# The output stores of a recurrent/expert layer move from GpSimd's DMA queues to SyncE's

**Profiler page.** How to read it: one execution, slowest core, us unless ns; L and a number is a source line. 1 busy time by engine, 2 the same in 40 slices (tenths; PEclk the granted TensorE clock), 3 DMA queues, 4 the chain that set the end, 5 groups by cost and what they waited for, 6 DMA issues and landing times.

```text
span 8011.8 us, 103724 instructions; the slowest of 8 cores (7993.3 to 8011.8 us)
## 1 busy us (share of the span) xinstructions
PE 7539.6 (94%) x34444; PEld 3420.8 (43%) x35136; DVE 4823.5 (60%) x7154; ACT 2532.5 (32%) x4087; POOL 201.7 (3%) x386
## 2 busy tenths in 40 slices
PE   6999999999799999999979999999997999999997
PEld 3444444444344444444434444444443444444443
DVE  4556663576655666367665566636757555666664
ACT  4223331333422333233252223324325222233331
POOL 0000000000000000000000000000000000000000
PEclk9999999999899999999989999999999999999999
DMA  5666667666322222222222222222212222222222
GB/s 101 144 141 151 144 140 158 151 135 151 98 74 70 79 74 75 77 73 72 77 89 77 74 72 75 74 77 75 72 67 84 82 74 74 75 72 74 72 77 88
DMA packets 215783, 743.10 MB, mean 93 GB/s; under 512 B 24624, under 2 KB 24624, under 8 KB 215136
## 3 DMA queue, kind: packets, MB, share of 16 engines
q1 hardware_dynamic: 165888, 570.50, 20.7%
q0 software_dynamic: 49376, 165.92, 12.7%
HBM read 730.04 MB, written 155.19 MB: 110 GB/s over the span
## 4 chain that ended last, share of the span: by engine, by line
PE 79%; DVE 10%; issue 6%; DMA 2%; ACT 2%; DVEq 0%; POOL 0%; ACTq 0%; POOLq 0%; SPq 0%
PE ps_gate L667 28%; PE ps_up L678 28%; PE ps_up L754 11%; PE ps_dn L754 10%; DVE sbuf L500 5%; DVE acc L725 2%; DMA wd<-dT 1%; DVE tsb L692 1%; PE ps_dn L436 1%; DVE ysl L505 0%; ACT abuf L798 0%; DVE carry L511 0%; DMA xb<-x 0%; ACT dtbf L448 0%; DVEq L126 0%
## 5 line engine op out<-in xcount | busy, mean ns | idle before, releaser
L667 PE MATMUL ps_gate<-xnT,wgub 128*128 128x512 bf16 x11052 | 2649.5, 380 | 51.8 <-DVE tsb L692 40.3
L678 PE MATMUL ps_up<-xnT,wgub 128*128 128x512 bf16 x11028 | 2647.9, 380 | 28.9 <-DVE acc L725 16.8
L687 ACT ACTIVATE tsb<-ps_gate 128x512 f32<-128x512 f32 x1408 | 840.6, 597 | 4311.0 <-PE ps_gate L667 4225.1
L692 DVE SCALAR_TENSOR_TENSOR tsb<-tsb,ps_gate 128x512 f32<-128x512 f32 x1408 | 962.9, 684 | 1324.8 <-ACT tsb L687 1225.9
L667 PEld LDWEIGHTS ps_gate<-xnT,wgub 128*128 128x128 bf16 x11264 | 1101.7, 98 | 1378.2 <-issue 66.6
L678 PEld LDWEIGHTS ps_up<-xnT,wgub 128*128 128x128 bf16 x11264 | 1103.9, 98 | 1353.9 <-issue 31.7
L754 PE MATMUL ps_up<-wd,act 128*128 128x512 bf16 x5528 | 1307.3, 379 | 136.2 <-DVE acc L725 114.7
L754 PE MATMUL ps_dn<-wd,act 128*128 128x512 bf16 x5504 | 1310.1, 381 | 58.1 <-DMA wd<-dT 35.6
L699 DVE SCALAR_TENSOR_TENSOR act<-tsb,ps_up 128x512 bf16<-128x512 f32 x1408 | 969.1, 688 | 375.4 <-PE ps_up L678 258.6
L725 DVE SCALAR_TENSOR_TENSOR acc<-ps_dn,wtok,acc 128x512 f32<-128x512 f32 x448 | 325.4, 747 | 1009.4 <-PE ps_dn L754 979.3
L486 ACT ACTIVATE bbuf<-du,cb 128x512 f32<-128x512 f32 x1024 | 731.0, 714 | 608.9 <-DVE sbuf L500 584.5
(11 more groups left out here) (78 smaller groups left out, 1194.2 us busy)
## 6 DMA issues: line engine op xcount, KB each, us to landing
wgub<-wgubf SPq DMA_DIRECT2D x528, 512.0 KB, 3.5
wd<-dbf SPq DMA_DIRECT2D x192, 512.0 KB, 3.6
wgub<-wgu POOLq DMA_DIRECT2D x176, 512.0 KB, 7.4
wgubf<-wgub SPq DMA_DIRECT2D x176, 512.0 KB, 6.0
wd<-dbf SPq DMA_DIRECT2D x96, 384.0 KB, 4.0
wd<-dT POOLq DMA_DIRECT2D x64, 512.0 KB, 7.7
dbf<-wd SPq DMA_DIRECT2D x64, 512.0 KB, 4.8
xres<-x SPq DMA_DIRECT2D x64, 256.0 KB, 3.1
```

What stands on the lines that cost most here:

```text
L667: last = e.matmul(GROT[ri][:], wgu[seq % NWB][:, kk, 0:128], xnT[:, kk, CH * c:CH * (c + 1)], start=(kk == 0), stop=(kk == G - 1))
L678: last = e.matmul(UROT[ri][:], wgu[seq % NWB][:, kk, 128:256], xnT[:, kk, CH * c:CH * (c + 1)], start=(kk == 0), stop=(kk == G - 1))
L687: lambda e, it=it, c=c, ri=ri: e.activation(out=tsb[(it * NCH + c) % 2][:], in_=GROT[ri][:], func=AF.Tanh, scale=0.5))
L692: lambda e, it=it, c=c, ri=ri: e.scalar_tensor_tensor(out=tsb[(it * NCH + c) % 2][:], in0=tsb[(it * NCH + c) % 2][:], scalar=1.0, in1=GROT ...
```

**Starting point.**

| what | value |
|---|---|
| time, lower of two runs | 8015.16 us |
| profiled execution, time / span | 8013.31 / 8011.8 us |
| spans of the eight cores | 7993.3 to 8011.8 us |
| mean granted TensorE clock | 0.987 to 0.989 |
| PE busy | 7539.6 us, 94% of the span |
| DVE busy | 4823.5 us, 60% |
| ACT busy | 2532.5 us, 32% |
| POOL busy | 201.7 us, 3% |
| stores of the output | 64 of 256 KB, issued by GpSimd |
| loads of `xres` | 64 of 256 KB, issued by SyncE |

**Reference program.**

```python
xn = layernorm(x)                                   # x: 16 x 2048 x 1024, f32
# recurrent part: per channel h, 16 states n, scanned over 2048 steps
dt = softplus(einsum('bth,gh->btg', xn, W_dt) + b_dt)
state = exp(dt*A) * state + dt*A * B_mat * xn[..., None]
s = einsum('bhn,hn->bh', state, C_mat) + D_vec * xn
# expert part: one shared and seven routed experts, two chosen per token
expert(h, g, u, d) = einsum('...i,hi->...h', silu(h @ g.T) * (h @ u.T), d)   # I = 2816
f = expert(xn, sg, su, sd) + sum_e w[..., e] * expert(xn, rg[e], ru[e], rd[e])
out = x + s * silu(f)
```

**Patch.** The store of an output tile is issued by SyncE under a queue name of its own (`sd0`) instead of by GpSimd under one of six names in turn. The other DMAs that SyncE issues go in turn over four names (`sd1` to `sd4`) instead of five. The place of the store in the program is the same: behind the addition of its tile, ahead of the load of the next tile's `xres`.

```diff
     def sd_queue(self):
         self._sd_rr += 1
-        return "sd%d" % (self._sd_rr % self.NSD)
+        return "sd%d" % (1 + self._sd_rr % (self.NSD - 1))
+
+    def out_queue(self):
+        return "sd0"
...
-        p.op(p.gd_queue(), [ksv], [("outdma", u, i, hh)],
+        p.op(p.out_queue(), [ksv], [("outdma", u, i, hh)],
              lambda e, i=i, hh=hh, sv=sv, xrow0=xrow0: e.dma_start(
                  out=out_hbm[xrow0:xrow0 + 128, HH * hh:HH * (hh + 1)],
                  in_=sv[:, 0:HH]))
```

**Outcome.** Change in run time: +1.0%.

The change made the kernel a little slower: the ratio of its times to those of before is 1.0103, with a 95% interval of 1.0065 to 1.014. The undisturbed times are 8065.66 (the profiled execution), 8081.31, 8084.07 and 8124.02 us, against 8009.63 to 8016.61 us before. The mean span of the cores, over all executions, gives the same: 8053.5 us after (13 dies) against 8001.5 us before (19 dies).

A forecast was written before the change was run, and what follows sets the result against it. The prediction took TensorE to bound the kernel, but not at the three unit starts and in the last expert's down projection, where the change acts. Its terms, 79 - 14 + 21 = +86 us (1.1%), gave 8100 us, range 8045 to 8150 us.

The forecast's parts named there:

- The main cause: Unit starts and last down projection: the store, ahead of the next load, waits for its addition; the load loses its lead.
- the size of the loop at the unit starts: Three unit starts: 4.8 us a tile instead of 3.05, 15 x 1.75 = 26 us each, 79 us in all.
- The 4.8: Unit starts, per tile: addition 0.70 us, store issue 0.33, load 3.1, wake-up 0.15, load following a store 0.5.
- The wait behind the last tiles: First gate/up tile at unit starts: last store lands in about 3 us instead of 7.70, giving back 14 us over three.
- The end: Last down projection: second half's weights wait behind the eighth addition's store, 14 us; the other half adds 7 x 0.96 = 7 us.
- The way past 2%: Load lands twice as slowly behind the store, 6.2 us: starts cost 196 us, end about 57, 8266 us; slower by over 2% 0.06.
- the two side claims: SyncE's four load names instead of five should cost nothing; GpSimd's released time is on no path.

**Where the prediction held and which of its steps failed.**

**The main cause was the one forecast.** The store of an output tile now stands in SyncE's program ahead of the next tile's load of `xres` and waits for its own addition, so the load loses its lead, and every addition waits for a load that was issued behind the previous one. VectorE's wait for these loads rose from 0.4 to 117.5 us, and the span by 52 us. With the load put ahead of the store, and all else as in the change, the step between additions fell back from 4.35 to 3.20 us and the span from 8057.4 to 8002.1 us on the same core; with the stores left on GpSimd and only the load's lead taken away (one buffer for the loads instead of two), the kernel took 1.0047 times as long as before (interval 1.0029 to 1.0065).

**The step that failed is the size of the loop at the unit starts.** The sum put the step between additions at 3.05 us before and 4.8 us after, so 15 steps in three starts at 79 us. Measured, the steps are 3.20 and 4.43 us on the slowest cores, and they cost 55.6 us (199.4 against 143.8 us). Both ends were wrong. The 3.05 came from a miscount: the addition at 2130.40 us is the fifteenth of the start, and the sixteenth follows at 2132.66 us, so 45.68 us are 14 steps, not 15, and the mean step is 47.94/15 = 3.20 us. The rows of the kernel before (timeline of unit 1's start):

```profile
2132.66 0.69 DVE L815 TENSOR_TENSOR tsb<-tsb,xres 128x512 f32<-128x512 f32 x1 [0.17 <-DVE tsb L809]
...
2139.48 0.60 ACT L687 ACTIVATE tsb<-ps_gate 128x512 f32<-128x512 f32 x1 [10.40 <-DMA out<-tsb]
...
2141.01 3.57 PE L667 MATMUL ps_gate<-xnT,wgub 128*128 128x512 bf16 x8 [12.79 <-DVE tsb L692]
```

The 4.8 held an estimated 0.5 us for a load that follows a store on the same queue, which no run shows: the load lands in 3.1 us in the median behind the store, as it did before. It also held an estimated 0.15 us for wake-up; in a turn of the loop after the change the addition (0.70 us), the issue of the store (0.34) and the load to its landing (2.92) leave 0.25 of 4.21 us for the hand-overs.

**The wait behind the last tiles was put on the wrong store.** The prediction let the first gate/up tile wait for the last store of a start, which would land in 3 us instead of 7.70: 14 us back over three starts. Before, that tile waited for the fifteenth store, whose staging tile its tanh writes; the sixteenth addition was on no path. After, the fifteenth store lands in about 2 us, while VectorE still waits for the load of the sixteenth tile, and TensorE is held by the sixteenth addition. From the sixteenth addition to the first matmul that had to wait, the three starts took 22.5 us before and 4.3 us after, so 18.2 us came back, and TensorE began the next expert 37.4 us later in them instead of 55.6. That 14 lies near 18.2 is in part luck. With the load put ahead of the store, where the steps are as short as before, the early release stood alone: the three starts were 14.8 us shorter than in the kernel before.

**The end had the right mechanism and came out smaller.** It was put at +21 us: 14 for the second half's weights, which now wait for the eighth store, and 7 for the second half's steps. On the slowest core the ninth addition came 13.6 us later, measured from the first, and the seven steps of the second half took 3.4 us more. The agreement of the 14 is in part luck: the first seven steps took 33.7 us on that core, as forecast (7 x 4.8), but 30.2 to 32.5 us on the other seven. Not forecast were the 3.0 us that the last store saves: from the last addition's start to the end of the kernel it is now 3.3 us instead of 6.3. That makes +14.0 us in all.

**The sum and the forecast.** So 79 - 14 + 21 = 86 us were 55.6 - 18.2 + 14.0 = 51.4 us on the slowest cores, and 52.0 us in the mean over cores. The forecast time, 8100 us, and its range of 8045 to 8150 us hold the runs of 8065.66 to 8124.02 us, but that the ratio of the timed runs, 1.0103, lies so near the forecast 1.1% is in part chance: it rests on the slowest cores of three runs.

**The way past 2% did not come.** It asked for loads that land twice as slowly behind a store; their median stayed at 3.1 us. And the two side claims held: four names instead of five changed nothing (1.0, interval 0.9988 to 1.0013), and GpSimd's released time bought nothing that the account shows, since the kernel outside the starts and the end differs by 1.1 us in the mean of eight cores.

The Trainium skill, Perfetto Trace Analysis, section DMA Optimizations, suggests that it may make sense to give the inputs to one issuing engine and the outputs to another. These runs agree with it where the store came ahead of the next load (+52 us), and limit it where the load was put ahead of the store on the same engine: no slower than the kernel before, 7.0 us under it in the mean over cores. The Trainium skill, DMA: Bandwidth & Descriptors, section Anatomy of one DMA — SWDGE (gpsimd) path, says that a DMA's semaphore wait happens on the issuing sequencer before dispatch. The section describes GpSimd's path; the rows of SyncE here agree with it, since the load is issued 0.38 us behind a store that had waited for its addition.

**What to carry to other kernels.**

Before moving a DMA to another engine's instruction queue, list what is issued behind it there: if it waits for a result, everything behind it waits too, prefetches above all, and their buffers no longer help. Put the loads for later tiles ahead of the store in the program; here that took the whole cost at the unit starts away. Weights that the next stage needs should by the same argument stand ahead of the store too (not tried here: with the loads alone put ahead, the last down projection's second half still began 9.4 us later than before). When a store's wait is taken off a path, look at what the waiting engine does next: here it was an addition that stood ahead in VectorE's program. When steps are counted from a trace, count the rows between the two ends; here an end that was one row too early cost 0.15 us a step in 45 steps.

**What the runs showed of the hardware that was not expected.**

- A load of 256 KB issued about 0.4 us behind a store of 256 KB by the same engine landed in 3.1 us in the median, as the loads of the kernel before did. Its issue held SyncE longer: 0.43 us in the median instead of 0.33.
- The stores landed in 2.2 us (2.0 to 2.9) from SyncE and in 3.4 us (2.3 to 7.7) from GpSimd. This is not the queue alone: from SyncE with a load issued just ahead of each store, the median was 3.2 us, and at the unit starts the weight loads, which used to be in flight beside the last stores, are now issued behind them. Which of the two made the 7.70 us was not separated.
- The mean granted clock of the slowest core went from 0.987 to 0.984, with TensorE idle for longer at the starts. The account closes within 1 us without a term for it: the first eight gate/up matmuls behind a start take 3.57 us before, after, with the load ahead and with one buffer alike, at a granted clock of 0.50 (the lower level, 1.2 GHz) from 2141.0 to 2146.0 us before and from 2155.8 to 2160.0 us after, and 1.89 us later on.
